# Gated cross-attention of a perceiver: weights multiplied with each other, the gate one tile behind

## The diff under test

For the two score products and the gate's first half, the weights are multiplied with each other once, ahead of the tiles: `m_latent`, `m_context`, `n_gate` and the bias terms. In each tile `projections` replaces the queries, keys and folded queries, and the context queries go: the context rows are read as loaded, with one more bias product in each score. The gate takes its first half from the weighted context `pc`, scaled now by the inverse sum and with its last key multiplied on GpSimd. Turning the gate's input and the latent attention move into the turn behind, where VectorE applies the gate after it has kept the next values. The pack of weights has one more 256 x 256 matrix.

```diff
...
+        m_latent, m_context, n_gate = (sb(k, [P, C, D]) for k in ("m_latent", "m_context", "n_gate"))
+        vectors, constants = sb("vectors", [P, 8]), sb("constants", [1, 2])
...
-                wait(sp, s["sel_ready"], i + 1)
+                wait(sp, s["s1_ready"], i + 1)
...
+            def last_key(n):
+                pool.wait_ge(s["rows_loaded"], n * (16 * (BT + 1)))
+                wait(pool, s["inv1_ready"], n)
+                nc.gpsimd.tensor_scalar(tail[:], ctx_last[:], probs1[:, K2:KEYS], rinv1[:], ALU.mult,
+                                        ALU.mult).then_inc(s["tail_ready"], 1)
...
+            def weight_products():
+                for bank, left, right in ((ps_m, "Wq_c", "Wk_s"), (ps_gate, "Wk_c", "Wq_s")):
+                    for oc in range(C):
+                        product(bank[:, oc * D:oc * D + D], lambda h: wt[left][:, h, chunk(oc)],
+                                lambda h: wt[right][:, h, :])
+                for k, (weight, bias) in enumerate((("Wk_s", "bq_c"), ("Wq_s", "bk_c"), ("Wq_c", "bk_s"),
+                                                    ("Wk_c", "bq_s"))):
+                    for oc in range(C):
+                        product(ps_s1[:, C * k + oc:C * k + oc + 1], lambda h: wt[weight][:, h, chunk(oc)],
+                                lambda h: cols[bias][:, h:h + 1])
+                for k, (left, right) in enumerate((("bq_c", "bk_s"), ("bq_s", "bk_c"))):
+                    product(ps_s1[0:1, 16 + k:17 + k], lambda h: cols[left][:, h:h + 1],
+                            lambda h: cols[right][:, h:h + 1])
+                for oc in range(C):
+                    last = product(ps_x[:, oc * D:oc * D + D], lambda h: wt["Wv_s"][:, h, chunk(oc)],
+                                   lambda h: wg[:, h, :])
+                last.then_inc(s["products_ready"], 1)
+                pe.wait_ge(s["bv_spread"], 1)
+                product(ps_y[:, 0:D], lambda h: bv_rows[:, h, :], lambda h: wg[:, h, :]).then_inc(
+                    s["gate_bias_ready"], 1)
...
+            def projections(n):
...
+                nc.tensor.matmul(ps_q_bk, ones[0:1, :], constants[:, 0:1], start=False, stop=True)
+                product(ps_k_bq, lambda c: w_context[:, c:c + 1], lambda c: xnT[:, c, :], stop=False)
+                nc.tensor.matmul(ps_k_bq, constants[:, 1:2], ones[0:1, :], start=False, stop=True)
+                for a, m in enumerate((m_context, m_latent)):
                     for oc in range(C):
-                        last = product(ps_qk[:, chunk(2 * a + oc)], lambda c: wt[k][:, c, chunk(oc)],
+                        last = product(ps_m[:, chunk(2 * a + oc)], lambda c: m[:, c, chunk(oc)],
                                        lambda c: xnT[:, c, :])
-                last.then_inc(s["qk_ready"], 1)
...
-                                   lambda c: selT[:, c, SEL * b:SEL * b + SEL], lambda c: kT[:, c, S * b:S * b + S])
+                    at = slice(S * b, S * b + S)
+                    dst = ps_x[64 * (b % 2):64 * (b % 2) + 64, S * (b // 2):S * (b // 2) + S]
+                    nc.tensor.matmul(dst, ones[0:1, 0:64], k_bq[:, at], start=True, stop=False)
+                    last = product(dst, lambda c: ctx_sel[:, c, SEL * b:SEL * b + SEL], lambda c: g[:, c, at],
+                                   start=False)
...
-                wait(pe, s["folded_kept"], n)
...
+            def turn_gate_in(n):
                 wait(pe, s["pc_kept"], n)
...
                 for c in range(C):
-                    last = nc.tensor.transpose(ps_t[:, D + c * P:D + c * P + P], pc[:, chunk(c)], ident)
-                last.then_inc(s["pc_turned"], 1)
+                    nc.tensor.transpose(ps_gate[:, chunk(C + c)], s2c[:, chunk(c)], ident)
+                for c in range(C):
+                    last = nc.tensor.transpose(ps_gate[:, chunk(c)], pc[:, chunk(c)], ident)
+                last.then_inc(s["gate_in_turned"], 1)
...
-                product(ps_t[:, 0:D], lambda c: pcT[:, c, :], lambda c: wt["Wv_s_T"][:, c, :]).then_inc(
+                pe.wait_ge(s["gate_in_ready"], n)
+                product(ps_c2s, lambda c: gate_in[:, c, :], lambda c: wt["Wv_s_T"][:, c, :]).then_inc(
                     s["c2s_ready"], 1)
...
-                product(ps_y[:, 0:D], lambda c: gate_in[:, c, :], lambda c: wg[:, c, :], 2 * C).then_inc(
+                if not isinstance(n, int) or n < NT:
+                    pe.wait_ge(s["ip_kept"], n + 1)
+                product(ps_y[:, 0:D], lambda c: gate_in[:, c, :], lambda c: n_gate[:, c, :], stop=False)
+                product(ps_y[:, 0:D], lambda c: gate_in[:, C + c, :], lambda c: wg[:, C + c, :], start=False).then_inc(
                     s["z_ready"], 1)
...
             def turn(i, now, ahead, ahead2):
...
                 if ahead:
                     turn_xn(n + 1)
                 if now and not_first(i):
-                    gate_product(n - 1)
+                    turn_gate_in(n - 1)
                 if ahead:
-                    queries_and_keys(n + 1)
+                    projections(n + 1)
                 if now:
                     interpolate(n)
-                if ahead:
-                    context_queries(n + 1)
+                    turn_probs(n)
+                if now and not_first(i):
+                    latent_attention(n - 1)
+                    gate_product(n - 1)
                 if now:
-                    turn_probs(n, ahead)
-                    context_attention(n)
+                    context_attention(n, ahead)
                     weighed_context(n)
                 if ahead:
                     values(n + 1)
-                if now:
-                    turn_context(n)
-                if ahead:
-                    fold_queries(n + 1)
-                if now:
-                    latent_attention(n)
-                if now:
-                    turn_gate_in(n, ahead)
+            weight_products()
+            pe.wait_ge(s["gate_bias"], 1)
             staged_tiles(pe, turn)
+            turn_gate_in(NT)
+            latent_attention(NT)
             gate_product(NT)
...
+            def keep_products():
+                act.wait_ge(s["products_ready"], 1)
+                for dst, bank in ((m_latent, ps_m), (m_context, ps_gate), (n_gate, ps_x)):
+                    nc.scalar.copy(dst[:].rearrange("p c n -> p (c n)"), bank[:])
+                nc.scalar.copy(vectors[:], ps_s1[:, 0:8])
+                nc.scalar.copy(constants[:], ps_s1[0:1, 16:18]).then_inc(s["products_kept"], 1)
...
+            def keep_projections(n):
+                act.wait_ge(s["projected"], n)
+                after(act, s["bias1_ready"], n - 1)
+                after(act, s["s1_ready"], n)
+                nc.scalar.copy(q_bk[:], ps_q_bk)
+                nc.scalar.copy(k_bq[:], ps_k_bq).then_inc(s["terms_kept"], 1)
                 for c in range(C):
-                    last = with_bias(selT[:, c, :], ps_sel[:, c * 256:c * 256 + 256], cols["bq_s"][:, c:c + 1])
-                last.then_inc(s["sel_kept"], 1)
...
-                nc.scalar.copy(folded[:].rearrange("p c n -> p (c n)"), ps_f[:, 0:D]).then_inc(s["folded_kept"], 1)
+                    last = with_bias(folded[:, c, :], ps_m[:, (C + c) * P:(C + c + 1) * P], u_latent[:, c:c + 1])
+                last.then_inc(s["folded_kept"], 1)
+                for c in range(C):
+                    last = with_bias(g[:, c, :], ps_m[:, c * P:c * P + P], u_context[:, c:c + 1])
+                last.then_inc(s["g_kept"], 1)
...
                 if now:
                     context_exps(n)
-                    latent_exps(n)
                 if ahead:
                     keep_xnT(n + 1)
                 if now and not_first(i):
-                    gate_exps(n - 1)
+                    keep_gate_in(n - 1)
+                if now:
+                    latent_exps(n)
                 if ahead:
-                    keep_queries_and_keys(n + 1)
-                    keep_selected(n + 1)
+                    keep_projections(n + 1)
                 if now:
                     keep_probs(n)
-                    keep_context(n)
-                if ahead:
-                    keep_folded(n + 1)
-                if now:
-                    keep_gate_in(n)
+                if now and not_first(i):
+                    gate_exps(n - 1)
+            keep_products()
             staged_tiles(act, turn)
+            keep_gate_in(NT)
             gate_exps(NT)
         @block.vector
...
+            def latent_inverse(n):
+                dve.wait_ge(s["exp1_ready"], n)
+                after(dve, s["tail_ready"], n - 1)
+                nc.vector.reciprocal(rinv1[:], rsum1[:]).then_inc(s["inv1_ready"], 1)
...
+            def differences(i, n):
+                dve.wait_ge(s["c2s_kept"], n)
                 dve.wait_ge(s["s2c_kept"], n)
+                after(dve, s["x_done"], n - 1)
                 nc.vector.tensor_tensor(diff[:], c2s[:], s2c[:], ALU.subtract).then_inc(s["diff_ready"], 1)
...
```

(121 more changed lines are left out.)

68 lines of the change are left out of this document (17 added, 51 removed).

## The computation

```python
def _L0_xattn_ref(char_emb, subword_emb, ...):
    ...
    Q_char = _linear(char_emb, Wq_c, bq_c)
    K_sub = _linear(subword_emb, Wk_s, bk_s)
    V_sub = _linear(subword_emb, Wv_s, bv_s)
    scores = jnp.einsum('bqh,bkh->bqk', Q_char, K_sub) * scale
    char2sub = jnp.einsum('bqk,bkh->bqh', jax.nn.softmax(scores, axis=-1), V_sub)
    Q_sub = _linear(subword_emb, Wq_s, bq_s)
    K_char = _linear(char_emb, Wk_c, bk_c)
    V_char = _linear(char_emb, Wv_c, bv_c)
    scores2 = jnp.einsum('bqh,bkh->bqk', Q_sub, K_char) * scale
    sub2char = jnp.einsum('bqk,bkh->bqh', jax.nn.softmax(scores2, axis=-1), V_char)
    if sub2char.shape[1] != L_char:
        sub2char = _interp_linear(sub2char, L_char)
    gate_in = jnp.concatenate([char2sub, sub2char], axis=-1)
    gate = jax.nn.sigmoid(jnp.einsum('blh,oh->blo', gate_in, Wg) + bg)
    return gate * char2sub + (1 - gate) * sub2char
```

## The kernel as it stood

| | |
|---|---|
| time, median of 3 (range) | 3682.81 us (3682.6 to 3683.21) |
| profiled execution, time and span | 3685.39 us, 3683.5 us |
| TensorE busy in the span | 3348.1 us (91%) |
| first sublayer: first matmul after the weights, last addition to x | 19.73 us, 283.44 us |
| TensorE, VectorE, ScalarE busy from 20 to 284 us | 224.04, 142.27, 89.85 us |
| from one tile's weighted context (147.77 us) back to the last one's (132.25 us) | 15.52 us |
| scores of the first tile; the last tile's value product | 30.66 us; 268.22 us |

### Its profile

The page is one execution under the profiler, slowest core; times in us unless marked ns, Lnnn a source line. Parts: engine busy times, 40 slices in busy tenths (PEclk is TensorE's granted clock), DMA queues, the critical chain, the costliest instruction groups (busy, mean ns, idle before and its releaser), DMA issues. The chain is left out here.

```text
span 3683.5 us, 106321 instructions
## 1 busy us (share of the span) xinstructions
PE 3348.1 (91%) x39542; PEld 2682.7 (73%) x39542; DVE 2151.1 (58%) x7122; ACT 1460.2 (40%) x4303; POOL 943.2 (26%) x1510
## 2 busy tenths in 40 slices
PE   6887897999996799999989999898999899997899
PEld 5667675777774688888877777686666688886776
DVE  3556422655645888887835665576433566666755
ACT  2334333555532233333314555564111255554522
POOL 0002111332321433333322333244211011111241
PEclk9998999999986899999999999998999999998799
DMA  5444235212103000000014111004211411110233
GB/s 201 159 142 193 96 103 129 57 52 63 56 2 120 2 2 2 2 2 2 2 49 85 46 42 41 26 2 152 97 45 56 114 41 39 38 37 2 76 103 114
DMA packets 170865, 238.25 MB, mean 65 GB/s; under 512 B 14440, under 2 KB 146472, under 8 KB 168808
## 3 DMA queue, kind: packets, MB, share of 16 engines
q1 hardware_dynamic: 163808, 216.14, 19.5%
q0 software_dynamic: 6816, 18.69, 1.4%
HBM read 213.81 MB, written 38.94 MB: 69 GB/s over the span
## 5 line engine op out<-in xcount | busy, mean ns | idle before, releaser
L3166 POOL TENSOR_TENSOR l1fu_second_weighed<-l1fu_second,l1fu_parts 128x256 bf16<-128x256 bf16 x384 | 254.8, 691 | 426.2 <-DVE l1fu_second L3410 426.2
L3229 PE MATMUL l1fu_ps_y<-l1fu_key_out,l1fu_weighed 128*128 128x256 f32 x1024 | 271.1, 411 | 2.8 <-DVE l1fu_weighed L3419 2.4
L3218 PEld LDWEIGHTS l1fu_ps_u<-l1f_xnT_all,l1fu_key_in 128*128 128x128 f32 x2048 | 246.3, 192 | 11.7 <-issue 6.7
L3218 PE MATMUL l1fu_ps_u<-l1f_xnT_all,l1fu_key_in 128*128 (+1 forms) x2048 | 246.7, 275 | 0.0
L3229 PEld LDWEIGHTS l1fu_ps_y<-l1fu_key_out,l1fu_weighed 128*128 128x128 f32 x1024 | 195.3, 201 | 35.3 <-DVE l1fu_weighed L3419 6.3
L3291 ACT ACTIVATE l1fu_act_out<-l1fu_ps_u 128x512 f32<-128x512 f32 x128 | 76.4, 597 | 285.1 <-PE l1fu_ps_u L3218 285.0
L3419 DVE TENSOR_TENSOR l1fu_weighed<-l1fu_act_out,l1fu_plane 128x512 f32<-128x512 f32 x128 | 92.0, 719 | 120.2 <-ACT l1fu_act_out L3291 83.8
L3405 DVE TENSOR_TENSOR l1fu_first<-l1fu_index,l1fu_counted 128x1024 bf16<-128x1024 bf16 x128 | 157.4, 1230 | 2.2
L3208 PE MATMUL l1fu_ps_p<-l1fu_second_weighed,l1fu_first 64*128 64x32 bf16 x6144 | 115.7, 193 | 40.2 <-POOL l1fu_second_weighed L3166 37.8
L3208 PEld LDWEIGHTS l1fu_ps_p<-l1fu_second_weighed,l1fu_first 64*128 64x128 bf16 x6144 | 101.2, 96 | 60.3 <-issue 48.6
L818 PE MATMUL l1x_ps_kv<-l1x_ctx_sb,weights 128*128 128x256 f32 x512 | 124.5, 387 | 7.4 <-DMA l1x_ctx_sb<-in_ctx_T_dram 5.7
(11 more groups left out here) (689 smaller groups left out, 8301.7 us busy)
## 6 DMA issues: line engine op xcount, KB each, us to landing
rows_by_expert<-in_zeros_dram SPq DMA_DIRECT2D x1, 17544.0 KB
l0x_ctxT<-in_ctx_T_dram SPq DMA_DIRECT2D x32, 514.0 KB, 4.4
l0x_ctx_rows<-in_ctx_dram SPq DMA_DIRECT2D x64, 256.0 KB, 3.4
l0f_w<-in_L_ffn_w_dram SPq DMA_DIRECT2D x16, 1024.0 KB, 5.3
l1x_ctx_sb<-in_ctx_T_dram SPq DMA_DIRECT2D x64, 256.0 KB, 2.8
l2x_ctx_sb<-in_ctx_T_dram SPq DMA_DIRECT2D x64, 256.0 KB, 2.8
l3x_ctx_sb<-in_ctx_T_dram SPq DMA_DIRECT2D x64, 256.0 KB, 2.8
l1x_mask_raw<-in_mask_int_dram SPq DMA_DIRECT2D x16, 514.0 KB, 4.0
```

Source lines behind the costliest of these rows:

```text
L3166: last = nc.gpsimd.tensor_tensor(second_weighed[:, k % 2, part], second[:, k % 2], parts[:, 1 - par, part, TC * k:TC * k + TC].unsqueeze(2 ...
L3218: last = nc.tensor.matmul(ps_u[:, k % 2, j, :], key_in[:, c, JS * k + j, :], xnT_all[:, c, bass.ts(tile, P)], start=(c == 0), stop=(c == C ...
L3229: last = nc.tensor.matmul(ps_y, weighed[:, k % 2, j, :], key_out[:, JS * k + j, :], start=(k + j == 0), stop=(k == K - 1 and j == JS - 1))
```

## Forecast, written ahead of the run

TensorE paces a first-sublayer turn before the change; after it, VectorE's longer chain keeps part of the saving. Turns save 12 us, the end 1, the start costs 8: 5 us faster, 3678 us, range 3664 to 3690.

## Timing with the edit

New time over old: 1.0025, so close to no change.

| | before | after |
|---|---|---|
| median of 21 and 20 executions, us | 3683.03 | 3692.57 |
| profiled span, us | 3683.5 | 3692.7 |
| first matmul; maxima of tile 1's scores, us | 19.73; 31.38 | 20.04; 50.73 |
| from these maxima to those of tile 16 (15 turns), us | 231.9 | 233.9 |
| from there to the last addition to x, us | 20.1 | 15.5 |

The ratio is 1.0025 with a 95% interval of 1.0014 to 1.0037: slower by 5 to 14 us. The median, 3692.57 us, is 2.6 us above the range that I gave. The first sublayer ended 16.7 us later in the profile: 19.4 us were lost before the first tile and 2.0 us in the turns, and 4.7 us were won at the end. The other sublayers took 7.5 us less.

A forecast was written before the change was run, and what follows sets the result against it.

The forecast's parts named there:

- A turn is then about 14.7 us, 0.8 less, and over 15 turns that gives 12 us: First sublayer's tile turns: 14.7 us each instead of 15.52, since not all of TensorE's saving comes off; 12 us saved.
- the start: Ahead of the tiles: weight products 11 us, copies 2, larger pack 1, shorter preparation of tile 1 gives 6 back; 8 us later.
- the end: End of the first sublayer, behind the turns: a gain of about 1 us.
- the slower rival: Turns stay near 15.5 us, only the start counts: 3690.5 us; chance 0.11 for slower by over 0.2%, none of its own.
- VectorE's chain: In each turn, values, gate, norm and maxima before the projections: 5.4 us from the values' end, then 9.2 without a wait.
- TensorE's own work: Its work in a first-sublayer turn, by distances between starts: falls from 13.7 to about 11.6 us, new bias products included.
- the 6 us: Ahead of the tiles: the shorter, warm preparation of tile 1 was to give 6 us back.

## Looking back

### Why the prediction was wrong

**Main cause.** The change was forecast to save 5 us (3678 us) and cost 9.5 (3692.57; ratio 1.0025, 1.0014 to 1.0037). The step that failed is "A turn is then about 14.7 us, 0.8 less, and over 15 turns that gives 12 us": it takes TensorE's clock as full in all turns. The new one-row and one-column products lower the granted clock. In nine of the fifteen turns of the whole kernel's profile it stood at 0.50 (1.2 GHz) for a part of the turn, though TensorE was busy for 95% of the fifteen turns (13.4 of 14.5 us, 93%, in one at full clock); before the change the clock was 1.00 in all, with TensorE busy for 87%. So the turns took 2.0 us more in sum and not 12 less. Fifteen turns of 14.5 us would have taken 217 us instead of 233.9, an estimate from the turns at full clock, so that the falls cost some 16 us.

This was shown with the first sublayer alone: it took 293.9 us before the change and 309.6 after, and with the narrow products of each tile replaced by full-width ones of about the same length it took 290.5 us, with the clock at 1.00 from 60 to 260 us. The narrow products' shape, and not their time, is worth 19.1 us by these medians and 11.8 between the fastest execution with narrow ones and the slowest with full-width ones; in the profiles, 14.8 us of it are in the turns. Whether it is the width itself or the changes of shape that come with it was not parted, since the full-width products remove both.

With those full-width products the kernel is 3.4 us faster than before the change, with ranges that overlap (288.3 to 294.1 against 292.4 to 294.7). That this is near the 5 us of the forecast is luck: in the profiles the start cost 19.5 us and not 8, the turns saved 15.7 and not 12, the end 3.8 and not 1. It is also luck that the measured time is near the 3690.5 us that I gave for the slower rival, turns of 15.5 us filled by VectorE's chain. The turns came to 15.6 us by the clock and not by that chain, which allowed 14.5, and the start's loss was over twice the 8 us of that sum, with the end and the other sublayers making up for it. That price lay above my own range, which ended at 3690.

The Trainium skill, page "TensorE: Matmul & The Clock Gate", Part 1, says that the clock gate is set "based on how busy the PE has been recently". The busy time in these profiles does not follow it: TensorE was busy for 87% of the turns before the change, at a clock of 1.00, and for 95% after it, with falls, and it worked 19.8 of 20 us around one fall.

**The turn.** I expected 14.7 us instead of 15.5, set by VectorE's chain: keep the values, apply the gate, norm, take the maxima, and only then the projections. That step held for the turns at full clock, which mostly took 14.5 us, and with the gate applied a turn later 13.7 to 14.6. With the falls, at up to 2.5 us each in the whole kernel's profile, the turns averaged 15.6 us there, against 15.5 before. The forecast also left out a wait: the context rows that the scores read are now loaded behind the last tile's scores, and TensorE waited for context data up to 2.0 us in a turn, 6.1 us of 200 with the first sublayer alone. The profile before shows no such wait there.

**TensorE's own work.** I expected it to fall from 13.7 to 11.6 us in a turn; it was 13.5. I had priced the new bias products by their own durations: 0.3 us in the scores and 1.2 in the projections. They cost 1.7 us in each. With the four one-row products of the scores issued together, the block fell from 2.31 to 0.95 us: each change between one-row and 128-row products had cost 0.23 us. The Trainium skill, page "TensorEngine Tiling (Array Packing)", Key Properties, says that changing the tiling mode drains TensorE; the 0.23 us would be its price if these changes of shape are such changes of mode, which the trace does not show.

That cheaper order made the kernel 7 us slower (316.6 us): TensorE came to wait 1.8 us for the norm just behind the scores, and with the narrow products left the clock fell in every later turn. So the wait is no cause by itself (with wide products, waits of up to 1.6 us did no harm), but beside narrow products the falls became regular with it. Without the narrow products and with nothing in their place, the clock fell too, behind waits of up to 2.6 us for the context and 2.2 for the norm; that kernel took 267.9 us nevertheless, as its work was 3.4 us a tile less.

**The start.** I added up 8 us: 11 for the weight products, 2 for copies and 1 for the larger pack, less 6 for a shorter preparation of tile 1. The first maxima came 15.5 us later with the first sublayer alone. There the first product came 1.0 us later, the weight products took 12.2 us, TensorE then waited 2.7 us for the norm, and the preparation of tile 1 took 10.9 us instead of 11.4. So 11 for the products and 2 for what follows them were nearly right, and the term that failed is the 6 us, of which 0.5 came. The granted clock was at 0.50 for most of that preparation (34.7 to 41.5 us), and new bias terms stand in it; what it takes at full clock was not measured. In the whole kernel the start cost 19.4 us, as the clock fell at 29.3 us already and the weight products took 16.3 us. Taking the first norm and the one-column products first brought only 0.3 us: the weight products took 16.2 us in that order, since the wide ones then went at half pace.

**The end.** It gained 4.7 us in the profile (2.7 with the sublayer alone) and not 1. That the gate's first half no longer waits for the latent attention is the likely reason, but was not tried.

**What stays open.** The first sublayer alone lost 15.7 us by the medians (11.8 between the two profiles), the whole kernel 9.5, with an interval up to 14. In the two profiles of the whole kernel the other sublayers made up 7.5 us, and their lengths moved by up to 9 us either way. Whether that is scatter of the clock or an effect of the change was not tried.

### What to carry to other kernels

Folding a bias into a product with one row or one column looks almost free by its duration. Price it by its changes of shape as well, and look at the granted clock in each turn after the change, not only in the whole. Here full-width work of the same length made the kernel 19.1 us faster. When a change puts narrow products in the place of full-width ones, look at the clock in the same stretch, and do not shorten narrow work just ahead of a wait of TensorE without looking at the clock again.

### What the runs showed of the hardware

- The granted clock fell from 1.00 to 0.50 while TensorE was busy without a gap, amid one-column products (at 29.3 us), and behind a stretch of one-row and 32-column products (at about 147.6 us); with full-width products of the same length in place of the one-row and one-column ones it did not fall from 60 to 260 us.
- TensorE was busy for 87% of the turns before the change, at a granted clock of 1.00, and for 95% of them after it, with the clock at 0.50 for a part of nine of fifteen turns.
- The record shows a granted clock of 1.00 from the first product on, although the first sixteen products before the change took 3.78 us and the same products 2.02 us later: ahead of its first fall the slow pace shows only in the durations.
- Each change between a one-row and a 128-row product cost about 0.23 us at full clock (six changes, 1.36 us).
- Four executions of one kernel took 305.94 to 314.27 us in the order of their mean clock, 0.911 to 0.869; with wide products and the gate applied later four took 289.22 to 291.79 us.
